# Four hand-written instruction orders of an eight-core audio tower, all rewritten

## Chip, cores and metric

One Trainium2 chip, all eight cores. Each core works on four of the 32 batches and writes its own part of the output; no core talks to another. The metric is the device time of the slowest core in microseconds (us).

## What is computed

For each batch of 375 steps and 64 channels, five layers follow one another on 367 positions of width 128:

```python
conv = conv1d(x, kernel)                      # 9 taps, 64 -> 128
v = conv * scale                              # 1/norm of the window, at most 1
h = relu(tanh(|v| * c) * sign(v) + bias)
# layer 0, attention over layernorm(h), one head:
n = layernorm(h)
embs = relu(n @ We1.T + be1) @ We2.T + be2
kq = relu(n @ Wk1.T + bk1) @ Wk2.T + bk2      # K, Q
h = h + softmax(Q @ K.T) @ embs
# layer 0, feed-forward; a core's four batches all belong to one expert:
n = layernorm(h)
xa = (layernorm(n) * g + b) @ attn_w.T + attn_b + n
h = h + gelu((gelu(xa @ fc1.T + b) @ fc2.T + b) @ next_w.T + b)
# layer 1, attention, 8 heads of 16:
n = layernorm(h)            # q, k, v are linear in n
h = h + softmax(q @ k.T / 4) @ v @ out_w.T + out_b
# layer 1, mixture of 8 experts of 256, the two best by softmax router:
n = layernorm(h)
h = h + sum_e comb[e] * (gelu(n @ W1[e] + b1[e]) @ W2[e] + b2[e])
```

## The kernel before

The four batches of a core are 0 to 3. The work of a batch is three streams: a (convolution, first attention, first feed-forward), b (attention with eight heads) and c (router and experts). Each of the four engines has one generator per stream and batch; each `yield` names the next step, and all instructions up to the next `yield` belong to it. `weave` (called by `run_streams`) walks one list per engine, `ORDER["gpsimd"]`, `"tensor"`, `"scalar"` and `"vector"`, 45, 604, 301 and 310 steps long, and at each name such as `b1.st5/2` lets the stream b of batch 1 issue the step `st5/2`. So the list is the program order of that engine, and it alone decides which batch's work comes first. Inside a stream the order of steps is fixed.

An engine takes its instructions strictly in that order. Every hand-over between engines is a semaphore, waited for at the start of a step, so an instruction whose input is late holds up all that stands behind it in its list, also that of other batches.

Batches 0 and 2 use one set of buffers (lane 0), batches 1 and 3 another (lane 1); each lane has three PSUM banks, and the expert streams c0, c1, c2 share two more. c3 uses lane 1's banks. A row of 367 positions is kept as three chunks of 124.

The steps that the text speaks of, with their lines. Stream a: `window` (sums of squares, on GpSimd, L503 to L506; on TensorE L697), `conv` (L708), `root` and `rstd1` (powers on GpSimd, L607), `clamp` (L1188 to L1190), `norm1` (L1202, L1203 and statistics L1163 to L1170), `turn1` (transposes; ScalarE makes the high part XHa at L1024, VectorE the low part XLa at L1218), `hid0` to `hid3` (L681 to L683, three matmuls each; `/e` for the other layer), `queries`, `keys` (L742), `emb`, `scores`, `exp` (L1047), `probsT`, `attend`, `fc1_0` to `fc1_3`, `fc2` (L811), `last`, `result` (L1297). Stream b: `norm1`, `scale1` (L1310), `turn1`, `bias` (L1323), `qk0` to `qk3` (ScalarE copies twice, L1092 and L1093; VectorE makes the key tiles KZ of two heads, L1338; GpSimd makes Q, L588, L663 and L666), `values`, `s0` to `s11` with `/1` (24 score matmuls, L867, each followed by one maximum on VectorE, L1354), `maxT` (M at L1360, 12 transposes at L876, four additions at L1365), `st0` to `st7` with `/1` and `/2` (24 transposed scores, L906, each followed by one exponential on ScalarE, L1112), `av0` after the fifth head and `av1` after the last (24 matmuls each, L890), `ctx`, `ctxT`, `proj`, `norm2`, `scale2`, and on GpSimd `rstd1` and `rstd2` (L641). Stream c: `turn2`, `router`, `x_low`, `top2`, `rank`, `first` (the first expert's two matmul groups), `combT`, `bias`, and for each expert e the steps `p`, `q` (L681 to L683; gelu on ScalarE, L1141) and `e` (L993; added up on VectorE, L1443).

Two rules of the waits matter. A score matmul waits until the maximum three places back has been read, a transposed score until the exponential in the same bank has been (three banks for the first 15, then two). And the copies of `qk2` on ScalarE wait for Q and KZ of `qk0`, those of `qk3` for `qk1`:

```python
yield f"b.qk{p}"
if p >= 2:
    s.wait_ge(l.q_out.sem, l.q_out.at(n, 2 * p - 2))
    s.wait_ge(l.k_out.sem, l.k_out.at(n, p - 1))
```

Score `s6` and those behind it wait for the Q that GpSimd makes in `qk2`, `s9` for `qk3`:

```python
if c == 0 and h % 2 == 0:
    pe.wait_ge(l.q_out.sem, l.q_out.at(n, h + 2))
    pe.wait_ge(l.k_out.sem, l.k_out.at(n, h // 2 + 1))
```

## Time and profile before

| | us |
|---|---|
| median of 3 runs | 364.11 (363.95 to 365.88) |
| span of the profiled execution, slowest core (core 1) | 364.5 |
| shortest span of a core in it | 359.4 |
| TensorE busy (matmuls) | 318.8 |
| VectorE busy | 226.0 |
| ScalarE busy | 184.9 |
| GpSimd busy | 83.7 |

The profile is of one execution. Times in it are microseconds from the first instruction; "PE" is TensorE, "PEld" its weight loads, "DVE" VectorE, "ACT" ScalarE, "POOL" GpSimd and "SP" SyncE, which issues the DMAs. A number such as L867 is a line of the kernel. Ends of matmuls are modelled, so the distance from one start to the next tells more than the length of one.

### The profile page before, as it was taken

How to read it: one execution, taken by the hardware profiler on the slowest of the kernel's cores; microseconds unless marked ns; L12 is line 12 of the kernel's file. 1: busy time of each engine (PE TensorE's matmuls, PEld its weight loads, DVE VectorE, ACT ScalarE, POOL GpSimd, SP SyncE). 2: the span in 40 equal slices, each digit the busy share in tenths (PEclk: the TensorE clock that was granted, in tenths of full speed). 3: DMA queues.
4: the chain of work that ended last, by engine and by line, in shares of the span. 5: the costliest groups of instructions: out<-in, count | busy, mean ns of one | idle time of the engine just before them, and what ended most of it. 6: DMA issues, size and time to landing. Idle time of an engine off the chain costs nothing.

```text
span 364.5 us, 5320 instructions; the slowest of 8 cores (359.4 to 364.5 us)
## 1 busy us (share of the span) xinstructions
PE 318.8 (87%) x1964; PEld 257.8 (71%) x1964; DVE 226.0 (62%) x637; ACT 184.9 (51%) x385; POOL 83.7 (23%) x106
## 2 busy tenths in 40 slices
PE   2949997977697997999999999898999998988994
PEld 2947976754485654758897998698986544678993
DVE  2388435667989764365451675879999814456332
ACT  0324443446247755456238544777577486355531
POOL 9588001105535004104100110036330000000000
PEclk9978998999778999889999999999999999899999
DMA  6970000000000000000000000000000000000001
GB/s 154 317 243 0 1 3 0 0 2 1 0 0 1 2 0 2 0 2 1 3 0 0 2 0 2 21 3 0 3 0 21 3 0 2 0 2 0 2 1 42
DMA packets 3330, 7.57 MB, mean 21 GB/s; under 512 B 428, under 2 KB 2408, under 8 KB 3048
## 3 DMA queue, kind: packets, MB, share of 16 engines
q1 hardware_dynamic: 3304, 7.23, 6.7%
q8 instruction: 15, 0.25, 0.3%
q14 instruction: 11, 0.09, 0.1%
HBM read 6.48 MB, written 0.75 MB: 20 GB/s over the span
## 4 chain that ended last, share of the span: by engine, by line
PE 50%; DVE 18%; issue 14%; ACT 8%; POOL 5%; DMA 3%; SPq 1%; DVEq 0%; ACTq 0%; POOLq 0%
PE P L742 5%; PE PC L993 5%; DVE KZ L1338 4%; PE P L867 4%; DVE MX L1354 4%; PE P L681 3%; PE P L993 3%; PE P L683 3%; PE P L682 3%; PE P L752 3%; PE P L890 3%; DMA WS<-in_split_w 3%; DVE HC L1443 2%; PE P L906 2%; PE P L708 2%
## 5 line engine op out<-in xcount | busy, mean ns | idle before, releaser
L1112 ACT ACTIVATE ET<-P 124x372 f32<-124x372 f32 (+1 forms) x96 | 40.4, 496 | 13.6 <-PE P L906 12.2
L1354 DVE TENSOR_REDUCE MX<-P 124x1 f32<-124x367 f32 x96 | 44.6, 530 | 3.9 <-PE P L867 3.7
L1141 ACT ACTIVATE G<-PC,C 128x372 f32<-128x372 f32 x48 | 26.8, 574 | 28.2 <-PE PC L683 27.8
L993 PE MATMUL PC<-W,G 128*124 128x128 f32 x288 | 37.3, 274 | 0.9 <-ACT G L1141 0.9
L867 PE MATMUL P<-KZ,Q 128*124 128x372 f32 x96 | 33.5, 415 | 4.7 <-DVE V L1345 3.5
L993 PEld LDWEIGHTS PC<-W,G 128*124 128x124 f32 x288 | 35.4, 186 | 1.8 <-ACT G L1141 1.2
L641 POOL TENSOR_TENSOR smB<-smB,POWER 124x3 f32<-124x3 f32 x8 | 6.8, 853 | 123.7 <-DVE smB L1170 123.7
L906 PE MATMUL P<-Q,KZ 128*124 128x372 f32 (+1 forms) x96 | 32.9, 392 | 2.3 <-ACT ET L1112 1.9
L607 POOL TENSOR_TENSOR smA<-smA,POWER 124x3 f32<-124x3 f32 (+1 forms) x12 | 12.2, 1020 | 87.3 <-DVE smA L1261 65.0
L867 PEld LDWEIGHTS P<-KZ,Q 128*124 128x124 f32 x96 | 19.1, 206 | 12.6 <-DVE MX L1354 6.3
L1092 ACT ACTIVATE QKR<-P,C 128x372 fp32r<-128x372 f32 x32 | 18.6, 580 | 17.2 <-PE P L683 13.1
L906 PEld LDWEIGHTS P<-Q,KZ 128*124 128x124 f32 (+1 forms) x96 | 16.7, 186 | 13.9 <-ACT ET L1112 10.4
L1443 DVE SCALAR_TENSOR_TENSOR HC<-PC,CB,HC 124x128 f32<-124x128 f32 x72 | 20.8, 344 | 8.1 <-PE PC L993 7.7
L1338 DVE SCALAR_TENSOR_TENSOR KZ<-QKR,C,QKF 64x372 fp32r<-64x372 f32 x32 | 22.3, 697 | 1.8 <-ACT QKF L1093 1.5
L681 PE MATMUL PC<-XHc,WH 128*128 128x372 f32 x48 | 19.0, 397 | 3.8 <-DVE HC L1443 2.2
L742 PE MATMUL P<-K,W 128*128 128x372 f32 x64 | 21.5, 479 | 0.3 <-ACT K L1029 0.3
L890 PE MATMUL P<-ET,V 124*32 124x372 f32 (+1 forms) x192 | 19.8, 536 | 0.9 <-ACT ET L1112 0.9
L1093 ACT ACTIVATE QKF<-P,C 128x372 f32<-128x372 f32 x32 | 18.6, 582 | 0.0
L708 PE MATMUL P<-W,XX 128*124 128x128 f32 x120 | 17.8, 317 | 0.0
L708 PEld LDWEIGHTS P<-W,XX 128*124 128x124 f32 x120 | 17.2, 228 | 0.0
L666 POOL TENSOR_TENSOR Q<-QKR,QKF 128x372 fp32r<-128x372 f32 x16 | 16.8, 1050 | 1.3
L742 PEld LDWEIGHTS P<-K,W 128*128 128x128 f32 x64 | 11.7, 190 | 6.8 <-ACT K L1029 0.9
(208 smaller groups left out, 720.1 us busy)
## 6 DMA issues: line engine op xcount, KB each, us to landing
WS<-in_split_w SPq DMA_DIRECT2D x1, 1536.0 KB, 15.9
W<-in_weights SPq DMA_DIRECT2D x1, 1280.0 KB, 18.7
W<-in_weights SPq DMA_DIRECT2D x1, 896.0 KB, 11.8
XX<-in_x SPq DMA_DIRECT2D x8, 95.5 KB, 6.5
FW<-in_ffw SPq DMA_DIRECT2D x1, 514.5 KB, 12.5
WS<-in_split_w SPq DMA_DIRECT2D x1, 512.0 KB, 9.2
out<-HC SPq DMA_DIRECT2D x4, 124.0 KB
W<-in_weights SPq DMA_DIRECT2D x1, 448.0 KB, 5.2
```

The costliest lines, as they stand in the source:

```text
L681: pe.matmul(o, wt[0], xt[0], start=True, stop=False)
L708: mm = pe.matmul(tm(1, l.P)[:, c, :], l.XX[:, c * TP + 2 * j:c * TP + 2 * j + TP], w("conv", j), start=(j == 0), stop=(j == NPAIR - 1))
L742: mm = pe.matmul(l.P[:, 2 * i, 0:NT], w("k2", 2 * j + i), l.K1[:, j, :], start=(j == 0), stop=(j == 3))
L867: pe.matmul(l.P[0:TP, (1 + u) % 3, 0:NT], chunk(l.Q[:, h // 2, :], c), l.KZ[:, h, :], start=True, stop=True).then_inc(l.s1_mm.sem, 1)
L890: mm = pe.matmul(l.P[32 * j:32 * j + 32, 0, 0:NT], l.V[0:keys(k), k, 4 * q + j, :], l.ET[0:keys(k), (4 * q + j) % ET_HEADS, k, :], start=( ...
L906: pe.matmul(l.P[0:keys(k), st_bank(i), 0:NT], chunk(l.KZ[:, h, :], k, keys(k)), l.Q2[:, h // 2, :], start=True, stop=True).then_inc(l.st_m ...
L993: mm = pe.matmul(tm((e + 1) % 2, k.PC)[:, c, :], chunk(k.G1[:, (2 * e + j) % 4, :], c), w("w2", 2 * e + j), start=(j == 0), stop=(j == 1))
L1112: s.activation(l.ET[0:rows, h % ET_HEADS, k, :], l.P[0:rows, st_bank(i), 0:NT], ACT.Exp, scale=FACTOR).then_inc(l.exp1.sem, 1)
L1141: s.activation(k.G1[:, t % 4, :], k.PC[:, bank, 0:NT], ACT.Gelu, bias=col("b1", t))\
L1338: last = v.scalar_tensor_tensor(out=l.KZ[r, 2 * p + i, :], in0=l.QKR[r, at + 1, :], scalar=col("kneg")[r, :], in1=l.QKF[r, at + 1, :], op0 ...
L1354: v.tensor_reduce(l.MX[:, u // CH, u % CH:u % CH + 1], l.P[0:TP, (1 + u) % 3, 0:L], AX.X, ALU.max)\
L1443: last = v.scalar_tensor_tensor(out=k.HC[:, c, :], in0=tm((e + 1) % 2, k.PC)[:, c, :], scalar=k.CB[:, c, e:e + 1], in1=k.HC[:, c, :], op0= ...
```

## The change

Only the four lists in `ORDER` change. Each list has the same step names as before, each as often, so every engine issues the same instructions with the same waits and buffers; what differs is where the steps of one stream stand among those of the others. No DMA is moved in SyncE's own list, but the second and third stores wait for the last expert sum of their batch, and that moves.

What is moved, by engine. GpSimd: `b1.presets` and `c0.split_w1` go behind `a1.rstd1`, `a1.window` goes ahead of `a0.root`, `b1.qk0` goes ahead of `b0.qk2`, and `b3.qk0` ahead of `b2.qk2`. TensorE: a1's first layer moves between a0's keys and scores; `b0.turn1` into a1.fc2; `b1.qk0` ahead of `b0.s0`; b0's transposed scores ahead of b1's scores; `b1.maxT` behind `b0.av1`; `b1.st5` and `c0.turn2` ahead of `a2.window`; `c1.e7` from before b2's transposed scores to behind them; `c2.first` into `b3.av1`. ScalarE: `c0.top2` ahead of `b1.st5/2`, `a2.exp` ahead of `c0.q2`, and the order among the streams as on TensorE. VectorE: `a0.turn1` ahead of `a1.clamp`, `b0.turn1` ahead of `a1.fc2`, `b1.turn1` ahead of `b0.qk3`, `b0.maxT` ahead of `b1.qk2`, `b2.maxT` ahead of `b3.qk2`, `c1.e6` and `c1.e7` behind `b3.maxT`.

The diff, cut to the lines that hold these places; in the tensor, scalar and vector lists nearly every other line is rewritten too:

```diff
--- before.py
+++ after.py
@@ -88,118 +88,116 @@
...
     "gpsimd": """
-        b0.presets a0.window b1.presets a0.root a1.window a0.rstd1 a1.root a0.split_fc1 c0.split_w1 a1.rstd1
-        b0.split_qk a0.rstd2 a1.rstd2 b0.rstd1 b1.rstd1 b0.qk0 b0.qk1 b0.qk2 b0.qk3 b1.qk0 b1.qk1 b1.qk2
-        b1.qk3 b0.rstd2 a2.window a2.root a2.rstd1 b1.rstd2 a3.window a3.root a3.rstd1 a2.rstd2 a3.rstd2
-        b2.rstd1 b3.rstd1 b2.qk0 b2.qk1 b2.qk2 b2.qk3 b3.qk0 b3.qk1 b3.qk2 b3.qk3 b2.rstd2 b3.rstd2
+        b0.presets a1.window a0.window a0.root a0.rstd1 a1.root a0.split_fc1 a1.rstd1 b1.presets b0.split_qk
+        c0.split_w1 a0.rstd2 a1.rstd2 b0.rstd1 b0.qk0 b1.rstd1 b0.qk1 b1.qk0 b0.qk2 b0.qk3 b1.qk1 b1.qk2 b1.qk3
+        b0.rstd2 a2.window a2.root a2.rstd1 b1.rstd2 a3.window a3.root a3.rstd1 a2.rstd2 a3.rstd2 b2.rstd1
+        b2.qk0 b2.qk1 b3.rstd1 b3.qk0 b2.qk2 b2.qk3 b3.qk1 b3.qk2 b3.qk3 b2.rstd2 b3.rstd2
...
-        a0.window a0.conv a0.conv/1 a0.conv/2 a1.window a1.conv a1.conv/1 a1.conv/2 a0.turn1 a0.hid0 a0.hid0/e
...
+        a0.window a0.conv a0.conv/1 a0.conv/2 a1.window a1.conv a1.conv/1 a0.turn1 a1.conv/2 a0.hid0 a0.hid0/e
+        a0.hid1 a0.hid1/e a0.hid2 a0.hid2/e a0.hid3 a0.hid3/e a0.queries a0.queries/1 a0.queries/2 a0.queries/3
+        a1.turn1 a0.keys a0.keys/1 a0.keys/2 a1.hid0 a1.hid0/e a1.hid1 a1.hid1/e a1.hid2 a0.keys/3 a0.emb
...
-        a1.fc1_1 a1.fc1_2 a1.fc1_3 a1.fc2 a1.fc2/1 a1.fc2/2 a1.fc2/3 b0.turn1 a1.last b0.qk0 b0.qk0/k b0.qk1
-        b0.qk1/k b0.qk2 b0.qk2/k b0.qk3 b0.qk3/k b0.values b1.turn1 b0.s0 b0.s0/1 b0.s1 b0.s1/1 b0.s2 b0.s2/1
...
-        b1.values b0.maxT b1.s0 b1.s0/1 b0.st0 b0.st0/1 b0.st0/2 b1.s1 b1.s1/1 b0.st1 b1.s2 b0.st1/1 b1.s2/1
-        b0.st1/2 b1.s3 b0.st2 b0.st2/1 b1.s3/1 b0.st2/2 b1.s4 b0.st3 b1.s4/1 b0.st3/1 b1.s5 b0.st3/2 b0.st4
-        b1.s5/1 b0.st4/1 b1.s6 b0.st4/2 b1.s6/1 b1.s7 b1.s7/1 b0.av0 b0.av0/1 b0.av0/2 b0.st5 b0.st5/1 b1.s8
...
-        b0.st7/1 b0.st7/2 b1.maxT b0.av1 b0.av1/1 b0.av1/2 b0.ctx b1.st0 b1.st0/1 b1.st0/2 b1.st1 b1.st1/1
-        b0.ctxT b1.st1/2 b1.st2 b1.st2/1 b0.proj b1.st2/2 b1.st3 b1.st3/1 b1.st3/2 b1.st4 b1.st4/1 b1.st4/2
-        b1.av0 b1.av0/1 b1.av0/2 a2.window a2.conv b1.st5 b1.st5/1 a2.conv/1 a2.conv/2 c0.turn2 b1.st5/2
-        b1.st6 c0.router b1.st6/1 b1.st6/2 b1.st7 b1.st7/1 b1.st7/2 c0.first b1.av1 b1.av1/1 b1.av1/2 c0.combT
...
-        b2.s11 b3.qk3/k b2.s11/1 b3.values c1.p6 c1.e6 c1.e6/1 c1.e6/2 c1.q6 b2.maxT c1.e7 c1.e7/1 b3.s0
-        b3.s0/1 b2.st0 c1.e7/2 b2.st0/1 b2.st0/2 b3.s1 b3.s1/1 b3.s2 b2.st1 b3.s2/1 b2.st1/1 b2.st1/2 b2.st2
...
-        c2.first b3.av1 b3.av1/1 b3.av1/2 c2.combT b3.ctx c2.bias c2.p0 b3.ctxT c2.e0 c2.e0/1 b3.proj c2.e0/2
...
+        a1.fc1_2 a1.fc1_3 a1.fc2 a1.fc2/1 b0.turn1 a1.fc2/2 a1.fc2/3 b0.qk0 a1.last b0.qk0/k b0.qk1 b0.qk1/k
...
+        b0.st0 b0.st0/1 b1.s0 b1.s0/1 b0.st0/2 b0.st1 b0.st1/1 b0.st1/2 b0.st2 b0.st2/1 b0.st2/2 b0.st3 b1.s1
+        b0.st3/1 b0.st3/2 b1.s1/1 b1.s2 b0.st4 b0.st4/1 b1.s2/1 b0.st4/2 b1.s3 b1.s3/1 b1.s4 b0.av0 b0.av0/1
+        b1.s4/1 b1.s5 b1.s5/1 b0.av0/2 b0.st5 b1.s6 b1.s6/1 b0.st5/1 b1.s7 b0.st5/2 b0.st6 b1.s7/1 b1.s8
+        b0.st6/1 b1.s8/1 b0.st6/2 b1.s9 b0.st7 b1.s9/1 b1.s10 b0.st7/1 b0.st7/2 b1.s10/1 b1.s11 b1.s11/1 b0.av1
+        b0.av1/1 b0.av1/2 b1.maxT b0.ctx b1.st0 b1.st0/1 b1.st0/2 b0.ctxT b1.st1 b1.st1/1 b0.proj b1.st1/2
+        b1.st2 b1.st2/1 b1.st2/2 b1.st3 b1.st3/1 b1.st3/2 b1.st4 b1.st4/1 b1.st4/2 b1.av0 b1.av0/1 b1.av0/2
+        b1.st5 b1.st5/1 c0.turn2 a2.window a2.conv c0.router b1.st5/2 b1.st6 a2.conv/1 a2.conv/2 b1.st6/1
+        b1.st6/2 c0.first b1.st7 b1.st7/1 b1.st7/2 b1.av1 b1.av1/1 b1.av1/2 a2.turn1 b1.ctx c0.combT a2.hid0
...
+        b3.values b3.s0 b3.s0/1 b2.st0/1 b2.st0/2 b2.st1 b2.st1/1 b2.st1/2 b3.s1 b2.st2 b3.s1/1 b2.st2/1 b3.s2
...
+        c1.e7 b3.st0 b3.st0/1 b3.st0/2 b2.av1 b2.av1/1 b3.st1 b3.st1/1 b3.st1/2 b2.av1/2 b3.st2 b3.st2/1
...
+        b3.st7/2 c2.router b3.av1 b3.av1/1 c2.first b3.av1/2 c2.combT b3.ctx c2.bias c2.p0 b3.ctxT c2.e0 c2.e0/1
...
-        b1.st4/1 b1.st4/2 b1.av0 b1.st5 b1.st5/1 a2.tanh c0.turn2 b1.st5/2 b1.st6 b1.st6/1 b1.st6/2 b1.st7
-        b1.st7/1 c0.top2 b1.st7/2 c0.first b1.av1 a2.turn1 c0.p0 b1.ctxT a2.hid0 a2.hid0/e a2.hid1 a2.hid1/e
...
-        a3.hid0 a3.hid0/e a3.hid1 a3.hid1/e a3.hid2 a3.hid2/e a3.hid3 a3.hid3/e c0.q2 a2.exp a3.queries
-        a3.keys a2.probsT a2.probsT/2 a3.exp c0.p3 a3.probsT a3.probsT/2 c0.q3 c0.p4 c0.q4 c0.p5 a2.turn2
...
+        b1.st4/2 b1.av0 b1.st5 b1.st5/1 c0.turn2 c0.top2 b1.st5/2 b1.st6 a2.tanh b1.st6/1 b1.st6/2 b1.st7
+        b1.st7/1 b1.st7/2 c0.first b1.av1 a2.turn1 a2.hid0 a2.hid0/e b1.ctxT c0.p0 a2.hid1 a2.hid1/e a2.hid2
...
+        a2.queries a3.hid2 a3.hid2/e a3.hid3 a3.hid3/e a2.keys a2.exp c0.q2 a3.queries a3.keys c0.p3 a2.probsT
+        a2.probsT/2 a3.exp c0.q3 c0.p4 a3.probsT a3.probsT/2 a2.turn2 a2.turn2/1 c0.q4 c0.p5 a2.fc1_0 c0.q5
...
-        a0.squares a0.window a0.clamp a0.split_hid a0.norm1 a1.window
-        a0.scale1 a1.clamp
-        a0.turn1 a1.norm1 a1.scale1 a0.queries a0.keys a0.emb
-        a0.scores a1.turn1 a0.scores/1 a0.scores/2 a1.queries a0.probsT a0.recip a0.attend a0.moments2 a1.keys
...
-        a1.scale3 a0.fc2 a0.last a1.attn a0.result b0.norm1 b0.scale1 a1.fc2 b0.bias a1.last b0.turn1 a1.result b1.norm1 b0.qk0 b0.qk1 b1.scale1 b0.qk2 b1.bias b0.qk3 b0.values b0.s0 b0.s0/1 b0.s1 b0.s1/1 b0.s2 b0.s2/1
...
-        b0.s9/1 b0.s10 b0.s10/1 b1.qk0 b0.s11 b0.s11/1 b1.qk1 b0.maxT b1.qk2 b0.maxT/0 b0.maxT/1 b0.maxT/2
-        b0.maxT/3 b1.qk3 b1.values b1.s0 b1.s0/1 b1.s1 b1.s1/1 b1.s2 b1.s2/1 b1.s3 b1.s3/1 b1.s4 b1.s4/1 b1.s5
...
-        b2.s11 c1.e5 b2.s11/1 b3.qk1 b2.maxT b3.qk2 c1.e6 b2.maxT/0 b2.maxT/1 b2.maxT/2 b2.maxT/3 b3.qk3
-        b3.values b3.s0 b3.s0/1 b3.s1 c1.e7 b3.s1/1 b3.s2 b3.s2/1 b3.s3 b3.s3/1 b3.s4 b3.s4/1 b3.s5 b3.s5/1
+        a0.squares a0.window a0.clamp a0.split_hid a1.window a0.norm1 a0.scale1 a0.turn1 a1.clamp a1.norm1
+        a1.scale1 a1.turn1 a0.queries a0.keys a0.emb a0.scores a0.scores/1 a0.scores/2 a0.probsT a0.recip
...
+        b0.norm1 b0.scale1 b0.bias b0.turn1 a1.fc2 a1.last a1.result b1.norm1 b0.qk0 b0.qk1 b1.scale1 b0.qk2
+        b1.bias b1.turn1 b0.qk3 b0.values b0.s0 b0.s0/1 b0.s1 b0.s1/1 b0.s2 b0.s2/1 b0.s3 b0.s3/1 b0.s4 b0.s4/1
+        b0.s5 b0.s5/1 b0.s6 b0.s6/1 b0.s7 b1.qk0 b0.s7/1 b0.s8 b0.s8/1 b0.s9 b0.s9/1 b0.s10 b0.s10/1 b0.s11
+        b0.s11/1 b1.qk1 b0.maxT b0.maxT/0 b0.maxT/1 b0.maxT/2 b0.maxT/3 b1.qk2 b1.qk3 b1.values b1.s0 b1.s0/1
...
+        b2.s10 c1.e5 b2.s10/1 b2.s11 b3.qk1 b2.s11/1 b2.maxT b2.maxT/0 b2.maxT/1 b2.maxT/2 b2.maxT/3 b3.qk2
...
+        b3.maxT/0 b3.maxT/1 b3.maxT/2 b3.maxT/3 c1.e6 b2.ctx b2.proj b2.norm2 b2.scale2 c1.e7 c2.router c2.x_low
```

## Rows read from the trace of the kernel before

**Rows 1.** Page, busy us by engine with instructions; granted clock in 40 slices.
```profile
PE 318.8 (87%) x1964; PEld 257.8 (71%) x1964; DVE 226.0 (62%) x637; ACT 184.9 (51%) x385; POOL 83.7 (23%) x106
...
PEclk9978998999778999889999999999999999899999
```
**Rows 2.** By stretch: its length, us busy of PE, PEld, DVE, ACT, POOL; granted clock; DMA.
```profile
83.00:116.00 33.00, 25.54 (x103) 19.82 (x104) 30.16 (x61) 18.18 (x36) 18.40 (x25) 0.79 0.00 0
116.00:135.00 19.00, 17.61 (x113) 10.34 (x111) 14.17 (x32) 11.12 (x26) 0.00 (x0) 1.00 0.00 1
135.00:166.00 31.00, 27.40 (x177) 19.24 (x176) 14.83 (x54) 16.40 (x39) 5.95 (x7) 0.89 0.01 1
166.00:241.00 75.00, 72.53 (x477) 64.19 (x476) 43.85 (x149) 39.64 (x79) 9.43 (x10) 1.00 0.01 3
241.00:275.00 34.00, 31.86 (x217) 29.78 (x217) 32.27 (x79) 23.98 (x48) 15.92 (x25) 1.00 0.00 1
275.00:293.00 18.00, 17.05 (x91) 9.91 (x90) 15.41 (x35) 10.63 (x26) 0.00 (x0) 1.00 0.05 12
293.00:317.00 24.00, 21.84 (x146) 12.05 (x145) 8.86 (x35) 14.91 (x36) 0.86 (x1) 0.93 0.00 1
317.00:360.00 43.00, 40.07 (x304) 38.36 (x303) 20.42 (x75) 20.05 (x36) 0.85 (x1) 1.00 0.01 2
```
**Rows 3.** Timeline, TensorE, 20 to 40 us: start, length, instruction, idle before it.
```profile
24.32 0.65 PE L681 MATMUL P<-XHa,WH 128*128 128x372 f32 x1 [2.16 <-DVE XLa L1218]
```
**Rows 4.** Timeline, VectorE, 20 to 38 us.
```profile
26.05 4.67 DVE L1203 TENSOR_SCALAR HA<-TOK 124x384 f32<-124x384 f32 x1
```
**Rows 5.** Timeline, GpSimd, 14 to 38 us.
```profile
25.69 4.81 POOL L628 TENSOR_TENSOR WL<-WS,WH 128x2048 fp32r<-128x2048 f32 x1
```
**Rows 6.** Timeline, TensorE, 76 to 86 us.
```profile
83.64 0.41 PE L681 MATMUL P<-XHb,WH 128*128 128x372 f32 x1 [1.19 <-DVE XLb L1327]
```
**Rows 7.** Timeline, VectorE, 79 to 131 us.
```profile
84.22 0.68 DVE L1163 BATCH_NORM_STATS2 stB<-HN 124x6 f32<-124x128 f32 x3
...
109.29 0.99 DVE L1354 TENSOR_REDUCE MX<-P 124x1 f32<-124x367 f32 x2
...
110.31 1.22 DVE L1338 SCALAR_TENSOR_TENSOR KZ<-QKR,C,QKF 64x372 fp32r<-64x372 f32 x2
...
126.36 3.66 DVE L1354 TENSOR_REDUCE MX<-P 124x1 f32<-124x367 f32 x8 [1.90 <-PE P L867]
```
**Rows 8.** Line L1112 of ScalarE: durations in ns (least, median, most).
```profile
L1112 ACT ACTIVATE ET<-P x96: 462/481/570, 116.1 to 308.9; 124x372 f32<-124x372 f32 x64, 119x372 f32<-119x372 f32 x32
...
L1112 ACT ACT_TABLE_LOAD  x2: 1283/1283/1283, 113.6 to 273.3; - x2
```
**Rows 9.** Timeline, TensorE, 111 to 136 us.
```profile
131.95 2.08 PE L890 MATMUL P<-ET,V 124*32 124x372 f32 x24
...
134.94 0.76 PE L906 MATMUL P<-Q,KZ 128*124 128x372 f32 x3
```
**Rows 10.** Timeline, TensorE, 141 to 166 us.
```profile
145.24 0.81 PE L697 MATMUL P<-W,E1t 128*124 128x1 f32 x6 [1.47 <-POOL E1t L506]
...
157.42 3.21 PE L890 MATMUL P<-ET,V 124*32 124x372 f32 x24
```
**Rows 11.** Timeline, ScalarE, 141 to 166 us.
```profile
148.62 0.85 ACT L1112 ACTIVATE ET<-P 124x372 f32<-124x372 f32 x2 [4.31 <-PE P L906]
```
**Rows 12.** Timeline, VectorE, 268 to 293 us.
```profile
277.85 0.86 DVE L1443 SCALAR_TENSOR_TENSOR HC<-PC,CB,HC 124x128 f32<-124x128 f32 x3
```
**Rows 13.** Waits of the DMA queue's own instructions: us in total, times, longest.
```profile
SPq L582 <- DMA out<-HC: 2.9, 1, 2.9
```
**Rows 14.** Timeline, TensorE, 300 to 318 us.
```profile
309.30 0.41 PE L681 MATMUL PC<-XHc,WH 128*128 128x372 f32 x1 [0.90 <-DVE XLc L1405]
```
**Rows 15.** Timeline, GpSimd, 75 to 150 us.
```profile
103.84 0.19 POOL L588 TENSOR_TENSOR GATE<-GATE 128x1 f32<-128x1 f32 x1 [7.68 <-ACT QKF L1093]
```
**Rows 16.** Timeline, TensorE, 94 to 103 us.
```profile
95.97 5.58 PE L867 MATMUL P<-KZ,Q 128*124 128x372 f32 x12 [2.19 <-DVE V L1345]
```

141 lines of the change are left out of this document (69 added, 72 removed).

## The prediction

> **What bounds the kernel now.** I read the page first, then the busy times by stretch, then the timeline of each engine in the stretches where TensorE was not full. The page [rows 1] has TensorE busy for 318.8 of 364.5 us and no other engine above 62%, so TensorE's idle time, 45.7 us, is what a new order can win. The clock line of the same group shows where the granted clock fell to its lower level (1.2 instead of 2.4 GHz): in slices that follow idle time. The stretches [rows 2] say who sets the pace. From 83 to 116 us VectorE is busy for 30.16 of 33 us and TensorE for 25.54: VectorE is the bound while b0's maxima and the key tiles of b0 and b1 are made. From 116 to 135 VectorE has 14.17 of 19 and ScalarE 11.12; the two alternate with TensorE. From 135 to 166 nobody is full (27.40, 14.83, 16.40 of 31): a chain of waits. From 166 to 241 TensorE has 72.53 of 75, and nothing is to be won. From 241 to 275 VectorE is full again (32.27 of 34), from 293 to 317 nobody is, and in the tail TensorE has 40.07 of 43. The same instructions run in another order, so every term below is a wait that disappears, appears or moves.
>
> **Term 1, the start.** a0.hid0 starts at 24.32 after 2.16 us of waiting for the low part of x, which VectorE makes only after a1.clamp [rows 3]. The new list has a0.turn1 first; ScalarE has made the high part more than a microsecond before, so hid0 starts some 0.9 us earlier. GpSimd's long subtraction (4.81 us, c0.split_w1) now stands behind a1.rstd1 and b0.split_qk. Beside it an elementwise step of a1.norm1 took 4.67 us [rows 4, 5]. Without it a1's input comes several us earlier and TensorE can put a1's first layer between a0's keys and a0's scores. b1.presets moves behind a1.rstd1 too; its memsets are first needed by b1's key tiles and stay covered. I take 1.5 us, from 0 (the new a1.window ahead of a0.root delays the root by some 4 us, which the wait for the split weights covers with nothing to spare; if it doesn't, 0.8 us is lost) to 1.9.
>
> **Term 2, b0's lead.** In the old list b0.turn1 stands behind all of a1.fc2, and b0.qk0 waits 1.19 us for b0's low part [rows 6]. The new lists put b0.turn1 into the middle of a1.fc2 on TensorE and ahead of a1.fc2 on VectorE: b0.qk0 some 2 us earlier, a1.result and b1.norm1 about 0.6 us later. From b1.norm1 at 84.22 to the last of b0's 24 maxima at 110.28 [rows 7] VectorE takes 26.1 us. The work in it is 24 maxima at one per 0.45 us (eight take 3.66, and they overlap) = 10.8, five key tiles at 1.22 = 6.1, and some 3.8 for the short steps (normalisation, bias, low part, values): 20.7. The rest, 5.4, is idle time for ScalarE's copies, TensorE queued behind b1.qk steps, and steps stretched beside GpSimd. With b0 2 us ahead the first kind goes; I take 22.7, so 26.1 - 22.7 - 0.6 = 2.8 us. Bounds: 0.8 (the two visible waits for copies and no more) and 4.
>
> **Term 3, the order of the first pair.** The list moves b0.maxT ahead of b1.qk2 and b1.qk3 on VectorE and lets three heads of b0.st run while VectorE makes these two key tiles and b1.values (2 x 1.22 + 0.56 = 3.0 us against nine exponentials of 481 ns that overlap, some 3.3 [rows 8]). The new b0.av0 is cut by b1.s steps, so VectorE's 1.90 us of waiting there [rows 7] ends. The price: VectorE now waits for the first transposed maxima, about 0.9 us, which b1.qk2 used to cover. Net 0.9 us, from 0.3 to 1.4.
>
> **Term 4, b1.maxT.** It moves behind b0.av1. Today av1 (2.08 us) stands between b1.maxT and b1.st0, which starts at 134.94 [rows 9], 4.9 us after VectorE's last maximum at 130.02 [rows 7]. In the new order av1 runs while VectorE takes the last maxima; what stays is M, the transposes of maxT, four additions at 0.45 and b0.ctx beside them: 3.5 us. Gain 1.4, from 0.6 to 1.5.
>
> **Term 5, a2's window.** b1.st5 stands behind a2.window and the first piece of a2.conv; TensorE waits 1.47 us for GpSimd's sums and ScalarE 4.31 us for b1.st5 [rows 10, 11]. Then c0.turn2, router, a tanh and b1's last heads follow one another, and b1.av1, two dozen matmuls, takes 3.21 us against 2.08 for b0.av1 [rows 9, 10], most of it at the lower clock. In the new order st5, st5/1 and c0.turn2 come first, b0.ctxT is one score ahead so that hb_ready and GpSimd's window come about 0.6 us earlier, and c0.turn2 comes 6 us earlier. Following both orders from b1.st0: the old one has b1.av1 done at 25.6 us, the new one at about 20, with c0.top2 ahead of st5/2 costing ScalarE 1.7 us of idle time in it; a2.turn1 then waits for a2.scale1, which stands behind c0.rank. By equal work this is 5.5 us. I take 3.5, as one late step returns much of it; from 1.5 (the wait for GpSimd alone) to 6.
>
> **Term 6, c1's last experts.** c1.e6 and c1.e7 (0.86 us of VectorE each [rows 12]) leave the full stretch at 241 to 285 for places where VectorE waits. The first is paid by the wait for the transposed maxima, as in term 3. The second and the waits between b3's maxima give about 2 us before b3.st0; c1.e7's 1.3 us on TensorE comes back later in a stretch with 2.2 us free [rows 2], so half counts. b2.turn1 gets the same lead as b0.turn1, but here VectorE stays full to b2.maxT, so I count nothing for it. Net 1.4, from 0.9 to 2. Its store moves from 279 to about 304 us and c2.bias waits for it: the last store took 2.9 us [rows 13], c2.bias comes after c2.first, today at 309.30 [rows 14], so it costs nothing; with c1.e7 later still it would be up to 2 us.
>
> **Term 7, c2's start.** c2.first waits 0.90 us at 309.30 and holds b3.av1 back [rows 14]. The new order runs two thirds of av1 first. I take 1.2, from 0 to 2.
>
> **Term 8, the full stretch.** From 166 to 241 any new order can only lose. TensorE idles 3.3% there; at the 6.8% of the tail [rows 2] it would idle 5.1 us, 2.6 more. I take 1.3, from 0 to 2.6. In this stretch ScalarE's list goes from exp to gelu and back once more (a2.exp, c0.q2, ..., a3.exp), two more table loads of 1.283 us [rows 8]. I cost them at nothing beyond this term: the gelu of c0.q2 is not needed until c0.e3, and the second load falls into the wait for a3's scores; with TensorE's independent a3 layers gone as cover, 2.6 us. "ScalarE: Activation LUTs" of the Trainium skill (What ACT_TABLE_LOAD costs) speaks against this order: a switch is a load plus a drain, 2.66 us together. By that estimate two more switches are 5.3 us and the sum would be 4 us less than below.
>
> **Sum.** 1.5 + 2.8 + 0.9 + 1.4 + 3.5 + 1.4 + 1.2 - 1.3 = 11.4 us. The profiled span is 364.5 and the median of the runs 364.11, nearly the same, so 364.1 - 11.4 = 352.7 us. All terms at their good ends give 18.8 (345.3), at their bad ends 0.0 + 0.8 + 0.3 + 0.6 + 1.5 + 0.9 + 0 - 2.6 = 1.5 (362.6).
>
> **Rivals.** (a) Half of it comes: the late terms are given back. If ScalarE's loads are exposed (2.6), term 5 is only its low end (1.5) and term 7 is nothing, the sum is 1.5 + 2.8 + 0.9 + 1.4 + 1.5 + 1.4 - 2.6 = 6.9, 357.2 us. For it: ScalarE takes its steps in order and waits often in 135 to 166. Against it: TensorE has other work queued. (b) Slower: GpSimd's list has b1.qk0 ahead of b0.qk2, and b3.qk0 ahead of b2.qk2. Today GpSimd waits 7.68 us for b1's copies and starts b1.qk0 at 103.84 [rows 15]. If b1's copies are not earlier than today, b0.qk2 can only end some 4.3 us later, at 108.1, and b0.s6, now the eleventh of twelve scores in a row at one per 0.45 us from 95.97, so at 100.5 [rows 16], waits 7.6 us; the second pair pays 2.4. Terms 2 and 3 are gone, and 7.6 + 1.3 + 2.4 - (1.5 + 1.4 + 3.5 + 1.4 + 1.2) = 2.3 us slower, 366.4 us. It decides once b1's first copy comes later than about 4 us ahead of b0.s6. I put it some 5 us ahead, since b1.turn1 and b1.qk0 now stand ahead of b0.s0 on TensorE. (c) The waits only change places: VectorE's sum in the two full stretches is the same and the tail takes the rest. 364 us within 1.8. (d) Switches of ScalarE's function decide: two loads and the drains around them lie on the path, and nothing else is won because ScalarE holds up all streams: 364.1 + 2 x 1.4 = 366.9 us, 1.4 being the load and the step to the next activation. This is what the rule of the Trainium skill ("ScalarE: Activation LUTs", Rules for kernel authors: do all of one set before switching) would make of it.
>
> **How the numbers follow.** Forecast (345 to 362) 0.58; (a) 0.22; still faster than 345.5 0.03; (c) 0.06; (b) 0.08; (d) 0.03. Faster by over 0.5% (1.8 us, about what a measurement of this kernel can tell from no change) is 0.83, within it 0.06, slower 0.11. The range 345.5 to 362.6 leaves out 0.03 below and 0.17 above less what of (c) falls into it. The predicted time is 352.7.
>
> **What would show it.** Term 1: a0.hid0 before 23.7 us. Term 2: b0's last maximum near 106 instead of 110.3. Term 3: no idle time of VectorE over 1 us among b1's maxima. Term 4: b1.st0 less than 5 us after b1's last score. Term 5: b1.st5 ahead of the window, ScalarE's 4.31 us gone, a2's first layer under 27 us after b1.st0 (now 31). Term 6: b3's last maximum about 2 us earlier relative to b2.maxT. Term 8: TensorE over 95% busy from a2's first layer to c1.turn2. The prediction fails if b0.s6 or b2.s6 waits for GpSimd, or if the clock falls in a stretch that is full now.

## The result, and the profile after

| | before | after |
|---|---|---|
| median of 4 runs each, on one chip | 365.0 us (363.95 to 366.02) | 348.43 us (348.05 to 348.93) |
| ratio, with its 95% interval | | 0.9546 (0.9515 to 0.9578) |
| span of the profiled execution, slowest core | 364.5 us (core 1) | 346.3 us (core 7) |
| mean of the eight cores' last instruction | 357.5 us | 338.8 us |

The change makes the kernel 4.5% faster: 16.6 us by the medians, where 11.4 were forecast. The predicted time was 352.7, the measured one is 348.4 and lies inside the range. The sign and the kind of gain were right; the sum was 5 us too small, and most of what it missed lies in terms 5, 6 and 8.

The page of the new kernel, engine busy times and the granted clock in 40 slices (for [rows 1]; line numbers are two lower than before):

```profile
PE 311.2 (90%) x1964; PEld 251.9 (73%) x1964; DVE 216.1 (62%) x637; ACT 185.3 (54%) x387; POOL 79.9 (23%) x106
...
PEclk9989999999679998999999999999999998999997
```

The same 1964 matmuls take TensorE 7.6 us less, though nothing was removed: fewer of them run at the lower clock level (mean granted clock 0.953 on the core profiled before, 0.965 after). TensorE's idle time fell from 45.7 to 35.1 us. Both are waits that went, one directly, one through the clock that fell behind them.

Busy times by stretch, cut where the same work lies as in [rows 2] (length, then PE, PEld, DVE, ACT, POOL, granted clock):

```profile
78.00:108.00 30.00, 24.64 (x105) 18.68 (x104) 25.92 (x58) 18.03 (x36) 15.52 (x25) 0.83 0.00 1
108.00:127.00 19.00, 18.82 (x114) 10.62 (x113) 15.98 (x35) 10.97 (x27) 0.00 (x0) 1.00 0.00 1
127.00:151.00 24.00, 21.68 (x145) 13.99 (x146) 13.06 (x50) 15.32 (x37) 5.96 (x7) 0.93 0.00 1
151.00:226.00 75.00, 74.06 (x494) 66.11 (x495) 44.26 (x150) 41.79 (x83) 9.47 (x10) 1.00 0.01 4
226.00:258.00 32.00, 31.32 (x215) 29.35 (x213) 30.09 (x76) 22.76 (x49) 15.03 (x25) 1.00 0.00 1
258.00:276.00 18.00, 17.31 (x96) 11.07 (x97) 16.39 (x37) 12.03 (x27) 0.00 (x0) 1.00 0.00 1
276.00:299.00 23.00, 22.22 (x155) 13.11 (x153) 10.05 (x40) 14.63 (x34) 0.86 (x1) 0.93 0.04 9
299.00:341.00 42.00, 40.06 (x305) 38.42 (x303) 20.50 (x75) 20.25 (x36) 0.85 (x1) 1.00 0.01 2
```

Two readings matter. From 108 to 127 us TensorE is busy for 18.82 of 19 us; before, in 116 to 135, it had 17.61: while b1's maxima are made, TensorE is now the bound, not VectorE. And the long full stretch has 74.06 of 75 us instead of 72.53: it got fuller, not emptier.

Where each of the 18.7 us went is told best by the same points of the work on all eight cores. The table is worked out from start times of rows (for the last maxima, their ends), as means of the eight cores. Behind b1.st0 most stretches agree among the cores to 0.15 us or better; two do not and are named later. In the profile of one kernel below (the eleventh) four cores ran at a lower clock throughout, and it is read on the other four. The stretches add up to 18.7 us and the medians to 16.6: the first is the mean of the cores in one execution of each kernel, the second is the slowest core's time over four.

| stretch | before | after | difference | forecast |
|---|---|---|---|---|
| start to b0.qk0 | 81.22 | 78.29 | -2.93 | terms 1, 2: |
| b0.qk0 to b0's last maximum | 26.57 | 25.15 | -1.42 | -4.3 together |
| to b1's last maximum | 19.90 | 19.73 | -0.17 | term 3: -0.9 |
| to b1.st0 | 4.91 | 3.63 | -1.28 | term 4: -1.4 |
| b1.st0 to c1.turn2 | 92.06 | 86.36 | -5.70 | terms 5, 8: -2.2 |
| c1.turn2 to c2.turn2 | 78.52 | 74.20 | -4.32 | term 6: -1.4 |
| c2.turn2 to c2.e0 | 11.10 | 9.42 | -1.68 | term 7: -1.2 |
| c2.e0 to the end | 43.24 | 42.04 | -1.20 | none |

### The profile page after: what moved, and what is told of

The parts are those of the page before. It is cut to its first block, busy times and chain, and to the rows that moved or that the text cites. A ratio compares the mean times of both kernels' runs of the same rounds, so it can differ in the third digit from the quotient of the medians.

```text
span 346.3 us, 5322 instructions; the slowest of 8 cores (342.2 to 346.3 us)
## 1 busy us (share of the span) xinstructions
PE 311.2 (90%) x1964; PEld 251.9 (73%) x1964; DVE 216.1 (62%) x637; ACT 185.3 (54%) x387; POOL 79.9 (23%) x106
## 4 chain that ended last, share of the span: by engine, by line
PE 62%; DVE 20%; ACT 8%; DMA 2%; issue 2%; POOL 2%; SPq 1%; DVEq 0%; ACTq 0%
PE PC L991 7%; PE P L865 5%; PE P L904 5%; PE P L740 5%; PE P L888 5%; DVE MX L1352 4%; PE P L679 4%; ACT ET L1110 3%; PE P L681 3%; PE P L680 3%; PE P L750 3%; PE P L991 3%; DMA WS<-in_split_w 2%; PE P L778 2%; DVE KZ L1336 2%
## 5 line engine op out<-in xcount | busy, mean ns | idle before, releaser
L1110 ACT ACTIVATE ET<-P 124x372 f32<-124x372 f32 (+1 forms) x96 | 39.7, 496 | 6.6 <-PE P L904 5.3
L865 PE MATMUL P<-KZ,Q 128*124 128x372 f32 x96 | 32.5, 412 | 0.4 <-DVE MX L1352 0.3
L605 POOL TENSOR_TENSOR smA<-smA,POWER 124x3 f32<-124x3 f32 (+1 forms) x12 | 12.2, 1021 | 83.3 <-DVE smA L1259 58.2
L888 PE MATMUL P<-ET,V 124*32 124x372 f32 (+1 forms) x192 | 20.6, 549 | 1.6 <-ACT ET L1110 1.6
L1336 DVE SCALAR_TENSOR_TENSOR KZ<-QKR,C,QKF 64x372 fp32r<-64x372 f32 x32 | 19.5, 610 | 0.4
L706 PE MATMUL P<-W,XX 128*124 128x128 f32 x120 | 16.3, 297 | 0.0
L1139 ACT ACTIVATE G<-P,C 128x372 f32<-128x372 f32 x16 | 9.0, 572 | 13.2 <-PE P L681 13.2
L1441 DVE SCALAR_TENSOR_TENSOR HC<-P,CB,HC 124x128 f32<-124x128 f32 x24 | 6.9, 345 | 14.6 <-PE P L991 14.6
```

What stands on the lines that cost most here:

```text
L865: pe.matmul(l.P[0:TP, (1 + u) % 3, 0:NT], chunk(l.Q[:, h // 2, :], c), l.KZ[:, h, :], start=True, stop=True).then_inc(l.s1_mm.sem, 1)
L888: mm = pe.matmul(l.P[32 * j:32 * j + 32, 0, 0:NT], l.V[0:keys(k), k, 4 * q + j, :], l.ET[0:keys(k), (4 * q + j) % ET_HEADS, k, :], start=( ...
L1110: s.activation(l.ET[0:rows, h % ET_HEADS, k, :], l.P[0:rows, st_bank(i), 0:NT], ACT.Exp, scale=FACTOR).then_inc(l.exp1.sem, 1)
L1139: s.activation(k.G1[:, t % 4, :], k.PC[:, bank, 0:NT], ACT.Gelu, bias=col("b1", t))\
L1336: last = v.scalar_tensor_tensor(out=l.KZ[r, 2 * p + i, :], in0=l.QKR[r, at + 1, :], scalar=col("kneg")[r, :], in1=l.QKF[r, at + 1, :], op0 ...
L1441: last = v.scalar_tensor_tensor(out=k.HC[:, c, :], in0=tm((e + 1) % 2, k.PC)[:, c, :], scalar=k.CB[:, c, e:e + 1], in1=k.HC[:, c, :], op0= ...
```

## The experiments

At b1.st0 and at c1.turn2 both orders have issued the same steps on every engine (of VectorE's list b0.ctx alone differs, which starts 0.1 us before b1.st0 in the new kernel). So the lists can be cut and joined there, and the first three kernels each carry one third of the change.

**1. The new order in front only.** Joined in all four lists; TensorE's, against the new kernel:

```diff
     b0.av1/2 b1.maxT b0.ctx
-    b1.st0 b1.st0/1 b1.st0/2 b0.ctxT b1.st1 b1.st1/1 b0.proj b1.st1/2
+    b1.st0 b1.st0/1 b1.st0/2 b1.st1 b1.st1/1 b0.ctxT b1.st1/2 b1.st2
...
```

> The new lists up to the first transposed exponential tile of b1 (b1.st0), the old ones from there on; at this point both orders have issued the same steps on every engine. Theory (each wait that went stays gone, nothing is given back later): terms 1 to 4 of the prediction give 6.6 us; the two traces, start to b1.st0, say 5.8 (of it 1.3 for b1.maxT behind b0.av1 and only 0.2 for the order of the first pair). So 5.8 us less than before, 5.0 to 6.6, and the stretches behind b1.st0 as long as before within 0.1 us. Rival (the waits change places): the later stretches grow and less than 3 us is left.

Measured: 0.9841 of the kernel before (0.9809 to 0.9872), 5.8 us less. Start to b1.st0 took 127.7 us (132.6 before, 126.8 in the new kernel); behind it every stretch was as before within 0.02 us, but for the two whose length varies among the cores in both kernels. Nothing that the front wins is given back. This is the 5.8 us that was expected.

**2. The new order in the middle only.** TensorE's list at its two joints, against the kernel before:

```diff
-    b1.st0 b1.st0/1 b1.st0/2 b1.st1 b1.st1/1
-    b0.ctxT b1.st1/2 b1.st2 b1.st2/1 b0.proj
+    b1.st0 b1.st0/1 b1.st0/2 b0.ctxT b1.st1 b1.st1/1 b0.proj b1.st1/2
...
     a3.attn c1.turn2 c1.router a3.fc1_0 a3.fc1_1 a3.fc1_2 c1.first
```

> The old lists up to b1.st0, the new ones from there to c1.turn2, the old ones behind it; at both cuts the two orders have issued the same steps. The prediction had 3.5 (term 5) less 1.3 (term 8) = 2.2 us for this stretch. The two traces say 91.7 us before and 86.1 to 87.8 after. Theory (both terms were sized too small, the long full stretch costs nothing although ScalarE loads two more tables in it): 5 to 6 us less than before. Rival (table switches on the path, the gain of the middle comes from arriving with another clock or another lead): 0 to 2.5 us less.

Measured: 0.9898 (0.9865 to 0.9931), 3.7 us less. b1.st0 to c1.turn2 took 88.0 us, 4.1 less than before; the new kernel needs 86.4. The 1.6 us between them are not the middle's order, which is the same: seven cores took 24.25 to 24.30 us from b1.st0 to a2.hid0 and one 22.61, where in the new kernel seven took 22.2 and one 23.87. So 0.4 us is there on every core (b1.av0 starts 7.4 us after b1.st0 here and 7.0 in the new kernel), and the other 1.2 come from how many cores took the longer form. It is also why this run stayed below the 5 to 6 us that were expected of it. By stretch (columns as above), first core 1 of this kernel, then its core 0, while b1.av0 runs:

```profile
140.00:142.00 2.00, 2.00 (x20) 0.73 (x16) 0.95 (x2) 0.00 (x0) 1.77 (x2) 0.50 0.00 0
```

```profile
141.00:143.00 2.00, 2.00 (x26) 0.85 (x19) 1.01 (x2) 0.27 (x1) 1.83 (x3) 1.00 0.00 0
```

And the same in the new kernel, core 7 and then core 1:

```profile
135.00:137.00 2.00, 2.00 (x20) 0.65 (x12) 0.48 (x1) 0.00 (x0) 1.37 (x2) 0.50 0.00 0
```

```profile
134.00:136.00 2.00, 2.00 (x23) 1.35 (x15) 0.16 (x1) 1.11 (x3) 1.05 (x2) 1.00 0.00 0
```

TensorE stands idle for 0.7 us in front of b1.av0 on every core. Behind that the granted clock is at its lower level (0.50, 1.2 GHz) on some cores and stays at 2.4 GHz on others, and the first kind pays 1.7 us.

**3. The new order at the back only.** TensorE's list at the joint, against the kernel before:

```diff
     a3.attn c1.turn2
-    c1.router a3.fc1_0 a3.fc1_1 a3.fc1_2 c1.first a3.fc1_3 a3.fc2 a3.fc2/1
+    c1.router a3.fc1_0 a3.fc1_1 c1.first a3.fc1_2 a3.fc1_3 a3.fc2 a3.fc2/1
...
```

> The old lists up to c1.turn2, the new ones from there to the end. The prediction had 1.4 (term 6) + 1.2 (term 7) = 2.6 us and nothing for b2.turn1's lead and for the last experts. The two traces say 7.2 us: 2.9 from c1.turn2 to b2.qk0, 1.5 from there to b2.st0, 1.0 to c2.turn2, 0.6 to 1.7 to c2.e0, 1.2 behind it. Theory (terms missing from the sum, each local): 6.5 to 7.5 us less than before. Rival (they need the lead that the front gives): under 4 us.

Measured: 0.9820 (0.9759 to 0.9881), 6.6 us less. From c1.turn2 to the end the cores took 125.1 us against 132.9 before and 125.7 in the new kernel. The three parts together give 5.8 + 3.7 + 6.6 = 16.1 us, the whole change 16.6. The three intervals are 1.2, 1.2 and 2.2 us wide to each side, so the sum alone shows independence only roughly; the stretches outside each spliced part, which kept their length, show it better. Rival (c), that waits only change places, is refuted, and so is the thought that the back needs the front's lead.

**4. b1 late, GpSimd's order kept: rival (b) by hand.** One move in TensorE's list of the new kernel:

```diff
-    b1.turn1 b1.qk0 b1.qk0/k b0.s0 b0.s0/1 b0.s1 b0.s1/1 b0.s2
+    b1.turn1 b0.s0 b0.s0/1 b0.s1 b0.s1/1 b0.s2 b1.qk0 b1.qk0/k
```

> The new kernel, but TensorE makes b1.qk0 and b1.qk0/k behind b0.s2 and not ahead of b0.s0, so that ScalarE's copy for b1 comes later while GpSimd's list still has b1.qk0 ahead of b0.qk2. This is rival (b) of the prediction brought on. In the new kernel GpSimd ends b0.qk2 at 94.4 us and b0.s6 starts at 95.2, so there is 0.8 us of room. If GpSimd's order is what would decide: b1's copy about 2.3 us later, b0.qk2 as much later, b0.s6 waits about 1.5 us and the time is 1 to 2.5 us above the new kernel. If GpSimd's place in the list does not matter (VectorE is the bound there and has other work): within 0.5 us of the new kernel.

Measured: 0.9625 (0.9544 to 0.9706) of the kernel before, where the new kernel has 0.9546: 2.9 us slower. The two intervals overlap a little; the stretch does not leave it open. b0.qk0 to b0's last maximum grew from 25.15 to 27.98 us, and on every core. That is more than the 1 to 2.5 us expected. Timeline of GpSimd in this kernel (start, length, instruction, idle before it), the gate of b1.qk0 and the last instruction of b0.qk2:

```profile
97.45 0.19 POOL L586 TENSOR_TENSOR GATE<-GATE 128x1 f32<-128x1 f32 x1 [8.70 <-ACT QKF L1091]
...
100.03 0.97 POOL L664 TENSOR_TENSOR Q<-QKR,QKF 128x372 fp32r<-128x372 f32 x1
```

and of TensorE, b0.s6:

```profile
101.10 0.84 PE L865 MATMUL P<-KZ,Q 128*124 128x372 f32 x3 [1.15 <-DVE MX L1352]
```

b0.s6 starts 0.10 us after GpSimd's product, so that is what it waited for, although the profile names VectorE. The mechanism of rival (b) is real. In the new kernel the same instruction ends in time:

```profile
93.40 0.98 POOL L664 TENSOR_TENSOR Q<-QKR,QKF 128x372 fp32r<-128x372 f32 x1
```

That is 94.4, and b0.s6 starts at 95.2. The new kernel keeps clear of it by 0.8 us, because b1's first copy comes 5.3 to 5.5 us ahead of b0.s6; the prediction had put it at some 5 and the point of decision at 4.

**5. Term 5 alone.** The kernel before with the new order from b1.st0 to c0.combT; c0.bias, c0.p0 and c0.e0 stay ahead of a2.hid0, as in the old order. The middle of TensorE's edit:

```diff
-    b1.av0/2 a2.window a2.conv b1.st5 b1.st5/1 a2.conv/1 a2.conv/2 c0.turn2 b1.st5/2
-    b1.st6 c0.router
+    b1.av0/2 b1.st5 b1.st5/1 c0.turn2 a2.window a2.conv c0.router b1.st5/2 b1.st6
+    a2.conv/1 a2.conv/2
...
```

> The old lists, with the new order for the stretch from b1.st0 to a2.hid0 alone (b1.st5 and c0.turn2 ahead of a2.window: term 5), and the old order again in the full stretch behind it. With the full stretch in the new order as well (the run before, middle_only) b1.st0 to c1.turn2 took 88.0 us in the mean of the cores against 92.1 in the old kernel. Theory (term 8 had the wrong sign: the new order of the full stretch has no idle time left in it and gives 1 to 2 us): 89 to 90 us here, 2 to 3 us less than before. Rival, as predicted (the full stretch costs 1.3 us and term 5 pays more): 86.7 us, 5.3 us less than before.

Measured: 0.9992 (0.9964 to 1.0020), no change that can be told. b1.st0 to c1.turn2 took 90.3 us: 1.8 less than before, 2.3 more than with the full stretch in the new order as well. (The 1.8 do not show in the time: the stretch from c2.turn2 to c2.e0, which varies by itself, was 0.6 longer, and the time is that of the slowest core.) The traces say where the 1.8 come from. Term 5's own part ends with b1.av1, which both orders issue before a2.hid0. In us, as means of the eight cores:

| | b1.st0 to the end of b1.av1 | from there to c1.turn2 |
|---|---|---|
| before | 25.09 | 66.97 |
| this kernel | 21.95 | 68.34 |
| new order to c1.turn2 (experiment 2) | 22.17 | 65.84 |
| new kernel | 20.52 | 65.83 |

So this kernel has 3.1 us of term 5, with six of eight cores at the lower clock in b1.av0, and loses 1.4 of them behind b1.av1, a loss that neither whole order has. In the new kernel term 5 is 4.6 us, and behind b1.av1 1.1 us more are won: term 8 is a gain of 1.1 and not a loss of 1.3. The run took 90.3 us where 89 to 90 were expected, but its 1.8 and 2.3 us are not the sizes of terms 5 and 8, as the loss of the splice is in both. TensorE's row at c0.bias, on core 1, shows that loss:

```profile
156.27 0.92 PE L972 MATMUL PC<-W,XFc 128*124 128x128 f32 x6 [1.52 <-DVE XFc L1428]
```

The old order has c0.bias ahead of a2.hid0. With c0.turn2 early and c0.bias still in that place, TensorE waits 1.52 us for VectorE's c0.combT. The new one has a2.hid0 in between. TensorE and ScalarE in the new kernel, from b1.av0 on:

```profile
134.05 3.74 PE L888 MATMUL P<-ET,V 124*32 124x372 f32 x24 [0.69 <-ACT ET L1110]
137.72 0.61 PE L904 MATMUL P<-Q,KZ 128*124 128x372 f32 x2
...
138.49 0.71 PE L695 MATMUL P<-W,E1t 128*124 128x1 f32 x6
...
146.91 2.08 PE L888 MATMUL P<-ET,V 124*32 124x372 f32 x24 [0.57 <-ACT ET L1110]
...
150.89 0.41 PE L679 MATMUL P<-XHa,WH 128*128 128x372 f32 x1 [0.40 <-DVE XLa L1216]
```

```profile
137.84 0.48 ACT L1097 ACTIVATE CT<-P 128x372 f32<-128x372 f32 x1 [3.84 <-PE P L888]
...
141.63 0.22 ACT L1133 ACTIVATE PRB<-LG 124x24 f32<-124x24 f32 x1 [1.78 <-DVE LG L1398]
```

b1.st5 stands ahead of the window, b1.av1 is back at full rate (2.08 us, [rows 10] had 3.21), and the window no longer waits. ScalarE's 4.31 us at b1.st5 [rows 11] are gone: its two exponentials follow the copy of b1.av0 at once. The wait at b1.av0 itself is an old one. The same copy on core 1, in the kernel before and then in the new one:

```profile
143.83 0.48 ACT L1099 ACTIVATE CT<-P 128x372 f32<-128x372 f32 x1 [2.20 <-PE P L890]
```

```profile
134.89 0.48 ACT L1097 ACTIVATE CT<-P 128x372 f32<-128x372 f32 x1 [2.21 <-PE P L888]
```

It is 3.84 us above because TensorE runs at the lower clock there on that core. New is the 1.78 us at c0.top2, which the prediction had put at 1.7.

**6. c0.q2 ahead of a2.exp again.** This was meant to take two table loads out of the new kernel. ScalarE's list:

```diff
-    a2.keys a2.exp c0.q2 a3.queries
+    a2.keys c0.q2 a2.exp a3.queries
```

> The new kernel, with ScalarE's c0.q2 ahead of a2.exp as in the old list, so that ScalarE goes from exp to gelu and back once less: 12 table loads and not 14. Theory (TensorE is full there, the loads lie beside it): within 0.3 us of the new kernel, the stretch a2.hid0 to c1.turn2 stays at 63.9 us. Rival (d): 1.4 us for each load and step, 2.8 us less than the new kernel. The Trainium skill ("ScalarE: Activation LUTs", What ACT_TABLE_LOAD costs) has 2.66 us for a switch with its drain; by that it would be 5.3 us less.

Measured: 0.9510 (0.9482 to 0.9537), against 0.9546 (0.9515 to 0.9578): the intervals overlap, and a2.hid0 to c1.turn2 took 63.96 us against 63.94. But the edit does not do what the expectation says. ScalarE has 14 table loads in this kernel, as in the new one, and 12 in the kernel before: c0.p3, another gelu, now stands between a2.exp and a3.exp and brings the switch back.

```profile
187.03 1.28 ACT L1139 ACT_TABLE_LOAD   x1
```

So the run moves a load by some 1.7 us and says nothing of what two loads fewer would be worth. The traces do. TensorE from a2.hid0 to c1.turn2, in the kernel before (core 1) and in the new one (core 7); the new order has more matmuls in this stretch, as c0.bias, c0.p0 and c0.e0 lie in it now:

```profile
165.90:227.60 61.70, 60.92 (x408) 54.54 (x407) 32.84 (x113) 30.87 (x63) 8.58 (x9) 1.00 0.00 1
```

```profile
150.89:214.80 63.91, 63.91 (x434) 57.84 (x435) 34.61 (x117) 33.46 (x67) 8.58 (x9) 1.00 0.00 1
```

The four loads of the new kernel around a2.exp and a3.exp (179.43, 185.73, 190.88 and 194.49 us) fall into 63.91 us in which TensorE has no idle time at all, at a granted clock of 1.00. ScalarE's rows show what one load costs and where it lies:

```profile
179.43 1.28 ACT L1045 ACT_TABLE_LOAD   x1
183.95 0.57 ACT L1045 ACTIVATE K<-P,smA 124x367 f32<-124x367 f32 x1 [3.24 <-DVE smA L1235]
...
185.50 0.21 ACT L1045 ACTIVATION_READ_ACCUMULATOR K<-P,smA 124x1 f32 x1
185.73 1.28 ACT L1139 ACT_TABLE_LOAD   x1
187.02 0.57 ACT L1139 ACTIVATE G<-PC,C 128x372 f32<-128x372 f32 x1
```

The first load falls into a wait that still has 3.24 us left when the load is done. The second stands between an instruction that ends at 185.71 and one that starts at 187.02: 1.31 us for the whole switch. The Trainium skill, "ScalarE: Activation LUTs" (What ACT_TABLE_LOAD costs), puts a switch at 2.66 us with its drain; this trace does not show the drain, and the measured 1.31 decides. Rival (d) is refuted, by these rows and by the result, which is 18 us below its 366.9.

**7. b2's lead undone.** The new kernel with the old order from c1.turn2 to b2.qk0; TensorE's and VectorE's lists:

```diff
-    a3.fc2/2 c1.combT b2.turn1 a3.fc2/3 c1.bias c1.p0 b2.qk0 a3.last b2.qk0/k
+    c1.combT a3.fc2/2 a3.fc2/3 c1.bias c1.p0 b2.turn1 a3.last c1.e0 c1.e0/1 c1.e0/2 b2.qk0 b2.qk0/k
...
-    b2.scale1 c1.combT b2.bias b2.turn1 a3.fc2 c1.bias a3.last a3.result
+    c1.combT b2.scale1 a3.fc2 b2.bias c1.bias a3.last b2.turn1 a3.result
```

> The new kernel, with the old order from c1.turn2 to b2.qk0 alone: b2.turn1 stands behind all of a3.fc2 on TensorE, and VectorE makes a3.fc2 ahead of it. The prediction counted nothing for this lead, since VectorE is full from b2's key tiles on. Theory (VectorE is full only once b2's input is there, so each us of lead counts): 1.7 to 2.9 us slower than the new kernel; c1.turn2 to b2.qk0 back at 12.8 us, b2.qk0 to b2's last maximum up to 1.2 us shorter. As predicted: within 0.3 us of the new kernel, because b2.qk0 to the last maximum gets shorter by as much.

Measured: c1.turn2 to b2's last maximum 42.55 us against 40.40, the same on every core to 0.03, so 2.2 us slower; all cores in the mean 2.0. b2.qk0 comes 2.9 us later, and 0.7 of it is made good by the last maximum. The run takes back the places of c1.first and c1.combT with that of b2.turn1, so the 2.2 us are those of the whole block. The time, 0.9542 (0.9507 to 0.9577), doesn't show it: seven of eight cores had the short form (8.48 us) of the stretch from c2.turn2 to c2.e0 this time, and the new kernel's mean there is 9.42. The stretches are the better witness. "I count nothing for it" was the mistake: VectorE is full once b2 is there and not before. The kernel before, by stretch, from c1.turn2 to b2.qk0:

```profile
227.60:240.40 12.80, 11.11 (x69) 9.16 (x69) 10.52 (x35) 8.76 (x16) 0.85 (x1) 1.00 0.06 15
```

VectorE has 2.3 us of idle time in it, and TensorE 1.7. I had read 241 to 275 [rows 2] and taken its start for given.

**8. Term 7 alone.** TensorE's list of the new kernel:

```diff
-    c2.router b3.av1 b3.av1/1 c2.first b3.av1/2 c2.combT
+    c2.router c2.first b3.av1 b3.av1/1 b3.av1/2 c2.combT
```

> The new kernel, with TensorE's c2.first ahead of b3.av1 as in the old list (term 7 alone). As predicted: 1.2 us slower, from 0 to 2, c2.turn2 to c2.e0 grows by that. Rival (most of what this stretch gained comes from c2.turn2's place and from c1.e7 leaving): under 0.4 us slower.

Measured: 0.9585 (0.9545 to 0.9625), 1.4 us slower than the new kernel by the ratios and 2.0 by the medians; c2.turn2 to c2.e0 11.82 us against 9.42 in the mean. The stretch has a shorter and a longer form in both kernels, 8.5 and 10.0 us in the new one and 10.6 and 12.0 here, with more cores in the longer one here; form against form the difference is 2.0. TensorE in this kernel, and then in the new one:

```profile
292.96 0.65 PE L679 MATMUL PC<-XHc,WH 128*128 128x372 f32 x1 [1.25 <-DVE XLc L1403]
...
295.09 3.95 PE L888 MATMUL P<-ET,V 124*32 124x372 f32 x24
```

```profile
291.23 2.67 PE L888 MATMUL P<-ET,V 124*32 124x372 f32 x16 [0.30 <-ACT ET L1110]
293.83 0.68 PE L679 MATMUL PC<-XHc,WH 128*128 128x372 f32 x1
```

The wait itself is 1.25 us; behind it b3.av1 takes 3.95 us instead of the 2.08 that the same matmuls took for b1.av1 at full clock. Most of the wait is paid a second time in clock.

**9. c0.split_w1 early.** GpSimd's list of the new kernel, one move:

```diff
-    a0.split_fc1 a1.rstd1 b1.presets b0.split_qk c0.split_w1 a0.rstd2
+    a0.split_fc1 c0.split_w1 a1.rstd1 b1.presets b0.split_qk a0.rstd2
```

> The new kernel, with GpSimd's c0.split_w1 back ahead of a1.rstd1 (one move in GpSimd's list). In the old kernel a1.norm1 took 7.43 us from 24.63 beside it, in the new one 2.29 us from 24.01. Theory (that slowdown is GpSimd's doing, and with a1.turn1 now ahead of a0.keys on TensorE it is paid in full): a1.norm1 near 7 us again, a1.turn1 4 to 5 us later, a0.hid0 to b0.qk0 3 to 5 us longer than 55.2. As the prediction sized it (some 0.9 of term 1 is the start, the rest comes from a1's earlier input): about 1 us. Rival (a1 is covered by a0's layers): under 0.5 us.

Measured: 0.9721 (0.9648 to 0.9793), 6.4 us slower than the new kernel by the ratios and 7.7 by the medians (356.1); a0.hid0 to b0.qk0 64.1 us against 55.2. It is the dearest single move of those tried, and nearly twice the 3 to 5 us expected in this stretch. Of the 8.9 us, 5.7 are there when a1.turn1 starts; the other 3.2 come behind it, and with them a lower granted clock (0.89, where the new kernel has 0.99). The stretch in this kernel and in the new one:

```profile
24.00:84.00 60.00, 49.86 (x256) 40.20 (x255) 33.80 (x86) 24.34 (x53) 16.67 (x13) 0.89 0.03 7
```

```profile
24.00:80.00 56.00, 50.34 (x282) 40.32 (x281) 31.95 (x92) 26.53 (x57) 19.54 (x16) 0.99 0.02 5
```

VectorE (a1.norm1's first step, a1.scale1), GpSimd (the long subtraction, the first memset of b1.presets) and TensorE (a1.turn1) in this kernel (core 5):

```profile
25.46 4.09 DVE L1200 TENSOR_TENSOR TOK<-TOK,ROW 124x384 f32<-124x384 f32 x1 [1.01 <-ACT TOK L1017]
...
32.25 5.49 DVE L1209 TENSOR_SCALAR NA<-HA,mvA,smA 124x128 f32<-124x128 f32 x3 [0.96 <-POOL smA L605]
```

```profile
24.51 4.63 POOL L626 TENSOR_TENSOR WL<-WS,WH 128x2048 fp32r<-128x2048 f32 x1
...
32.17 2.58 POOL L646 MEMSET KZ<- 128x2976 f32 x1
```

```profile
37.79 0.88 PE L713 MATMUL P<-W,NA 124*128 124x124 f32 x3 [5.88 <-DVE NA L1209]
```

and VectorE in the new kernel, the same steps:

```profile
24.01 0.56 DVE L1200 TENSOR_TENSOR TOK<-TOK,ROW 124x384 f32<-124x384 f32 x1 [1.01 <-ACT TOK L1017]
24.60 0.36 DVE L1201 TENSOR_SCALAR HA<-TOK 124x384 f32<-124x384 f32 x1
...
27.27 4.60 DVE L1209 TENSOR_SCALAR NA<-HA,mvA,smA 124x128 f32<-124x128 f32 x3 [0.96 <-POOL smA L605]
```

a1.norm1 is free of GpSimd, a1.scale1 still is not: b1.presets has taken the place of c0.split_w1 beside it.

**10. b0's lead undone.** TensorE's and VectorE's lists of the new kernel (ScalarE's a1.gelu moves ahead of b0.qk0 too):

```diff
-    a1.fc2 a1.fc2/1 b0.turn1 a1.fc2/2 a1.fc2/3 b0.qk0 a1.last
+    a1.fc2 a1.fc2/1 a1.fc2/2 a1.fc2/3 b0.turn1 a1.last b0.qk0
...
-    b0.scale1 b0.bias b0.turn1 a1.fc2 a1.last a1.result
+    b0.scale1 a1.fc2 b0.bias a1.last b0.turn1 a1.result
```

> The new kernel, with b0.turn1 behind all of a1.fc2 on TensorE, a1.fc2 and a1.last ahead of b0.bias and b0.turn1 on VectorE, and a1.gelu ahead of b0.qk0 on ScalarE, as in the old lists. As predicted (term 2): b0.qk0 2 us later, a1.result 0.6 us earlier, together 1.4 us or more slower than the new kernel; the same move for b2 was worth 2.2 us. Rival: the key tiles catch up, under 0.5 us slower.

Measured: 0.9566 (0.9481 to 0.9652), an interval that holds the new kernel's 0.9546, so the time does not tell. The stretches do: a0.hid0 to b0.qk0 2.3 us longer, b0.qk0 to the last maximum 0.5 shorter, 1.8 us in all, where 1.4 or more was expected. The first of them varies by some 2 us among the cores, so the 1.8 is less sure than the 2.2 of experiment 7.

**11. Five more moves.** From the new kernel:

```diff
 gpsimd
-    b0.presets a1.window
+    b0.presets b1.presets a1.window
 vector
-    b0.s11/1 b1.qk1 b0.maxT b0.maxT/0
+    b0.s11/1 b0.maxT b1.qk1 b0.maxT/0
...
-    b2.s11 b3.qk1 b2.s11/1 b2.maxT b2.maxT/0
+    b2.s11 b2.s11/1 b2.maxT b3.qk1 b2.maxT/0
 tensor
-    b0.av1/1 b0.av1/2 b1.maxT b0.ctx b1.st0 b1.st0/1 b1.st0/2
+    b0.av1/1 b1.maxT b0.av1/2 b1.st0 b1.st0/1 b1.st0/2 b0.ctx
...
-    c0.e7/2 a2.last a3.attn c1.turn2
+    c0.e7/2 c1.turn2 a2.last a3.attn
...
-    c1.e6 c1.e6/1 c1.e6/2 b2.maxT
+    c1.e6 b2.maxT c1.e6/1 c1.e6/2
 scalar
-    a2.gelu c1.turn2
+    c1.turn2 a2.gelu
```

> The new kernel with five more moves, each to be read in its own stretch. (1) VectorE b0.maxT ahead of b1.qk1: b0's last maximum to b0.st0 4.06 to about 3.4 us. (2) b3.qk1 between b2.maxT and b2.maxT/0, TensorE b2.maxT ahead of c1.e6/1: 2.81 us for b2's last maximum to b2.st0 grows, but b2.qk0 to b2.st0 falls from 33.3 to 32.6. (3) TensorE b1.maxT ahead of b0.av1/2, b0.ctx behind b1.st0/2: last maximum to b1.st0 3.63 to 2.9. (4) c1.turn2 ahead of a2.last on TensorE and ahead of a2.gelu on ScalarE: TensorE's 0.75 us ahead of c1.router go. (5) GpSimd's b1.presets directly behind b0.presets, not beside a1.scale1 (4.60 us beside it): a0.hid0 to b0.qk0 0.3 to 0.8 us less. Theory (waits are local, as the other runs show): 2.5 to 3.4 us less than the new kernel. Rival (each is taken back by the next wait, TensorE being full behind it): within 1 us of the new kernel.

Measured: 0.9554 (0.9425 to 0.9682), no difference from the new kernel that can be told, as the rival of the expectation has it; the 2.5 to 3.4 us did not come. Each move was read on cores 0, 1, 6 and 7 in both kernels. The first three did what they were meant to at their own place and lost it, or more, at the next. (1) b0's last maximum to b0.st0 4.06 to 3.57 us, but b0.st0 to b1's last maximum 15.67 to 16.52. VectorE, TensorE and the stretch on core 1:

```profile
105.72 3.19 DVE L1336 SCALAR_TENSOR_TENSOR KZ<-QKR,C,QKF 64x372 fp32r<-64x372 f32 x4
```

```profile
107.53 3.03 PE L904 MATMUL P<-Q,KZ 128*124 128x372 f32 x7 [0.55 <-ACT ET L1110]
```

```profile
108.00:110.00 2.00, 2.00 (x6) 1.31 (x6) 1.95 (x5) 2.00 (x6) 0.00 (x0) 0.51 0.00 0
```

The key tile b1.qk2 now meets GpSimd's products for b1.qk3, and the two tiles take 3.19 us together (2.58 in the new kernel), TensorE waits 0.55 us for ScalarE, and the clock falls to its lower level in a stretch that had it at 1.00. (2) b2.qk0 to b2.st0 33.26 to 32.95 us, all of it returned by b3's last maximum. (3) b1.st0 3.63 to 3.00 us after the last maximum, but b1.st0 to a2.hid0 grew to 23.8 us on all four: with b0.ctx behind the first head of b1 (three transposed scores), the chain b0.ctx, b0.proj, b0.norm2, b0.scale2, c0.turn2 and the window starts later: c0.turn2 comes 11.1 us after b1.st0 instead of 9.5. (4) failed in its own place: a2.scores to b2.qk0 took 44.97 us against 43.45. TensorE on core 1:

```profile
213.35 0.51 PE L940 MATMUL PC<-W,NBt 124*128 124x124 f32 x3 [1.05 <-DVE HC L1441]
...
216.81 0.44 PE L679 MATMUL P<-XHa,F1H 128*128 128x372 f32 x1 [1.12 <-DVE XLa L1282]
```

c1.turn2 itself waits for VectorE to add up c0.e7 and holds a3.attn back. (5) is the one that stayed: a1.turn1 waits for nothing, and a0.hid0 to b0.qk0 took 54.4 us against 54.9 on the same four cores. It was not run by itself.

**12. c0.split_w1 late in the old order.** GpSimd's list of the kernel before:

```diff
-    a0.split_fc1 c0.split_w1 a1.rstd1 b0.split_qk a0.rstd2
+    a0.split_fc1 a1.rstd1 b0.split_qk c0.split_w1 a0.rstd2
```

> The old kernel with one move: GpSimd's c0.split_w1 behind b0.split_qk, so that a1.norm1 runs beside nothing. In the new kernel undoing this move cost 8.9 us in the stretch a0.hid0 to b0.qk0. Theory (a wait counts only where the order exposes it: in the old list TensorE reaches a1.turn1 at 39.1 us behind all of a0's layers, 2 us after a1.scale1 is done even in the old kernel): a1.norm1 falls from 7.43 to about 2.3 us, a1.scale1 is done 5 us earlier, and the time does not change, a0.hid0 to b0.qk0 at 58 us within 0.5. Rival (the move is worth several us by itself, as c0.split_w1 slows more than a1.norm1): 2 us or more less than before.

Measured: 1.0009 (0.9992 to 1.0026), no change; a0.hid0 to b0.qk0 57.6 us in the mean against 58.2. VectorE and TensorE (core 2):

```profile
25.45 0.36 DVE L1201 TENSOR_SCALAR HA<-TOK 124x384 f32<-124x384 f32 x1
...
28.11 3.82 DVE L1209 TENSOR_SCALAR NA<-HA,mvA,smA 124x128 f32<-124x128 f32 x3 [0.96 <-POOL smA L605]
```

```profile
38.96 0.48 PE L713 MATMUL P<-W,NA 124*128 124x124 f32 x3
```

The step that took 4.67 us in [rows 4] takes 0.36, a1's input is there at 31.9 us, and TensorE still comes to a1.turn1 at 38.96. Alone, moving c0.split_w1 is worth nothing. Leaving it out of the whole change would have made the new kernel 6.4 to 7.7 us slower (experiment 9). The two halves, a free VectorE and TensorE's a1.turn1 ahead of a0's keys, are one edit.

## Why the prediction was right, and where it was not

**Terms 1 and 2** held as a sum (4.3 forecast, 4.35 measured) and not in their parts. Term 1 put 0.9 us on an earlier a0.hid0. Over eight cores a0.hid0 starts at 23.04 us before and at 23.12 after; the 24.32 of [rows 3] was the slowest core's, and the start varies by 2 us among cores. The gain came behind it: 3.0 us from a0.hid0 to b0.qk0. The lead of b0.turn1 is 1.8 us in all (experiment 10), inside term 2's bounds of 0.8 to 4 but below its 2.8. The collision with c0.split_w1, which term 1 had read from [rows 4, 5], was the right row with too small a price: going back would cost 8.9 us in this stretch. That b1.presets "stay covered" was half true: no one waits for the tiles, but VectorE waits beside the memsets.

**Term 3** was mis-sized: 0.9 forecast, 0.17 measured, below its low end of 0.3. VectorE's 1.90 us of waiting did go (the longest wait left is 0.94 us, before b1.s4/1), and b0.st0 came 1.35 us sooner after the last maximum, but b0.st0 to b1's last maximum grew by 1.2. The step that failed is that VectorE alone sets the pace there: TensorE is busy for 18.82 of 19 us.

**Term 4** was right: 1.28 of 1.4, and 3.63 us from the last maximum to b1.st0 where 3.5 stood.

**Terms 5 and 8** were wrong in their sum: 3.5 - 1.3 = 2.2 forecast, 5.7 measured. Term 5's mechanism was right, and so was the order as followed: b1.av1 done at 25.6 and at about 20 us after b1.st0, where most cores have 25.7 and 20.3. In the mean this part gives 4.6 us. The step that failed is the discount from 5.5 to 3.5, for which no row stood. Term 8 has the wrong sign: "any new order can only lose" looked at how little was left to win (3.3%) and not at what the new order does there. From the end of b1.av1 to c1.turn2 it wins 1.1 us, and TensorE has no idle time left between a2.hid0 and c1.turn2. That is 2.4 us from the forecast, the largest error of a single term. All tests of term 5 came out (b1.st5 ahead of the window, ScalarE's 4.31 us gone, a2.hid0 22.2 to 23.9 us after b1.st0), and term 8's with TensorE at 98.7% from 151 to 226 us. The two extra table loads, put at nothing, cost TensorE nothing.

**Term 6** was near for what it costed: 4.3 - 2.2 = 2.1 us are left for c1.e6, c1.e7 and the order of the second pair, where 1.4 (0.9 to 2) stood. These moves were not run by themselves. Its test depends on where one counts from: b3's last maximum comes 0.4 us earlier after TensorE's b2.maxT, 1.0 after VectorE's, and 2.1 after b2's last maximum; VectorE's b3.qk1 now lies ahead of that maximum, so the 2.1 is in part a shift of the mark. And the term counted nothing for b2.turn1, which with its block is 2.2 us (experiment 7). The reason given, that VectorE stays full to b2.maxT, holds only from b2.qk0 on.

**Term 7**: 1.25 us of waiting, as forecast, and more in clock behind it; undoing it costs 2.0 us form against form and 2.4 in the mean, at or above its high end of 2.

**No term** stood for the tail. From c2.e0 on 1.2 us went, 1.07 of it before c3.e0; c3.turn2 ahead of c2.e2/2 and c3.top2 ahead of c2.p3 are the likely cause, but this wasn't tried alone.

The rivals: (a), with 357.2 us, and (c) are refuted by the result and by experiments 1 to 3, (d) by the rows at experiment 6. (b) is a true mechanism that the change passes with 0.8 us to spare. Together the terms that were too small (6.4 us: 3.5 for 5 and 8, 2.9 for 6, before the tail's 1.2 and term 7's 0.5) outweigh term 3's 0.7. That the measured time lies inside the range owes something to its width: the errors are nearly all to one side. The discount taken "as one late step returns much of it" was not needed for this change; experiment 11, where three moves were returned by the next wait, shows that it is not a foolish thought in general.

## What to carry to other kernels

Before a hand order is costed, ask of every "full" stretch when it can begin; a lead into it counts for most of its length even where nothing inside it can be won (2.2 of 2.9 us for b2, 1.8 of 2.3 for b0). A wait of TensorE with the lower clock behind it is paid more than once (1.25 us cost 2.0 in experiment 8), so end those first. A collision of VectorE with GpSimd is worth as much as the order of the other engines exposes (nothing in experiment 12, 6 to 8 us in experiment 9): cost the two edits together, and look what GpSimd does next in the place that you clear. When an edit is meant to remove something, count it in the trace before its time is read: experiment 6 removed no load. And where two orders are spliced, look for a wait that only the splice has, as in experiment 5.

## What the runs showed of the hardware that was not expected

- VectorE steps that read and write on-chip tiles stand still beside GpSimd. The step scale1 of stream a, three instructions, took 0.86 us for a0 (at 19.67 us in the new kernel). For a1 it took 4.60 beside b1.presets' memsets, 3.82 beside b0.split_qk and 5.49 beside the memsets and the step behind them. VectorE steps that read matmul results (P) did not: in the new kernel a0.queries and a0.keys took 0.6 us each at 38 us, beside c0.split_w1. The Trainium skill, "SBUF — State Buffer" (SBUF: two separate sides), has the two engines share a port pair by an exclusive lock, where the loser blocks and does not slow; that agrees with 0.36 us turning into 4.67, a step that ended at 30.72 where GpSimd's subtraction ended at 30.50 [rows 4, 5].
- The same order, with the same idle time ahead, keeps or loses the clock from core to core: 22.2 or 23.9 us from b1.st0 to a2.hid0 in the new kernel (granted clock 1.00 or 0.50 in b1.av0), 27.7, 29.4 or 31.0 before; 8.5 or 10.0 us from c2.turn2 to c2.e0. What an edit does there is read only from all cores.
- Away from such places the means over eight cores of the same stretch, behind b1.st0, agree to 0.03 us from kernel to kernel, so a change of 0.5 us can be read from a profile where the time of the whole kernel varies by more than 1 us.
